# A decoder layer on one core: GpSimd's constants of the later stages are filled in its waits for scans instead of between a group's decays and its keys

**Profiler page.** One profiled execution on the slowest core, in us unless ns is written; L12 is line 12 of the kernel. 1 busy time (PEld: TensorE's weight loads), 2 busy tenths in 40 slices (PEclk: granted clock), 3 DMA queues, 4 the chain that ended last, 5 costly groups with the idle time before them and its releaser, 6 DMA issues.

```text
span 703.7 us, 16486 instructions
## 1 busy us (share of the span) xinstructions
PE 544.8 (77%) x4188; PEld 434.6 (62%) x4188; DVE 445.2 (63%) x1601; ACT 416.1 (59%) x1223; POOL 390.7 (56%) x492
## 2 busy tenths in 40 slices
PE   5786887789878778789888546786878868767596
PEld 2464656567666556567665336676867767767464
DVE  6689999558766767666776776444444444444246
ACT  5577988258655556565655225556555655566427
POOL 5576564011456556555566667665655655656722
PEclk9889999779999989795976569998888898989899
DMA  5000100112222222222226555323222222221097
GB/s 195 16 19 28 40 2 13 32 36 54 72 70 77 73 72 76 68 76 66 61 64 190 171 139 134 108 83 84 78 70 70 78 77 77 73 70 47 19 332 266
DMA packets 86502, 59.42 MB, mean 84 GB/s; under 512 B 39052, under 2 KB 76946, under 8 KB 86192
## 3 DMA queue, kind: packets, MB, share of 16 engines
q1 hardware_dynamic: 76624, 41.33, 21.6%
q0 software_dynamic: 8672, 16.93, 7.2%
q10 hardware_dynamic: 1152, 0.53, 0.3%
HBM read 32.32 MB, written 23.22 MB: 79 GB/s over the span
## 4 chain that ended last, share of the span: by engine, by line
PE 35%; DVE 15%; issue 10%; another core or an unknown queue 5%; DMA 4%; ACT 3%; DVEq 3%; POOL 2%; SPq 0%; POOLq 0%; ACTq 0%
PE bank L990 10%; PE bank L1000 10%; PE bank L774 3%; DMA yin<-ys 3%; PE bank L791 3%; DVE wcur L1887 2%; DVE yout L1897 2%; DVEq L1885 2%; DVE mx L1631 2%; PE bank L903 2%; PE bank L979 1%; PE bank L800 1%; PE bank L812 1%; POOL bd L585 1%
## 5 line engine op out<-in xcount | busy, mean ns | idle before, releaser
L634 POOL DMA_INDIRECT ys<-yout,xin x143 | 146.7, 1026 | 92.0 <-DVE yout L1897 48.5
L607 POOL DMA_INDIRECT xs<-xrow,slots x128 | 128.8, 1006 | 74.7 <-issue 32.0
L990 PE MATMUL bank<-xinT,wcur 128*128 128x128 f32 x572 | 91.8, 311 | 49.6 <-DVE wcur L1887 37.7
L990 PEld LDWEIGHTS bank<-xinT,wcur 128*128 128x128 f32 x572 | 82.1, 220 | 59.0 <-ACT xinT L1325 39.0
L1334 ACT ACTIVATE hid<-bank,wcur 128x128 f32<-128x128 f32 x286 | 82.3, 380 | 50.5 <-PE bank L1000 29.6
L1887 DVE COPY wcur<-wall 128x642 f32 x143 | 68.0, 518 | 56.0 <-DVE yout L1897 37.2
L1631 DVE TENSOR_REDUCE mx<-bank 128x4 f16<-128x308 f32 x128 | 61.1, 477 | 49.8 <-PE bank L774 27.0
L1897 DVE SCALAR_TENSOR_TENSOR yout<-bank,xin,wcur 128x128 f32<-128x128 f32 x143 | 43.3, 343 | 75.1 <-PE bank L1000 54.4
L1000 PE MATMUL bank<-wcur,hid 128*128 128x128 f32 x572 | 88.1, 304 | 2.8 <-ACT hid L1334 2.3
L1000 PEld LDWEIGHTS bank<-wcur,hid 128*128 128x128 f32 x572 | 81.7, 220 | 3.4 <-ACT hid L1334 2.7
L1221 ACT ACTIVATE Ex<-bank 77x512 f32<-77x512 f32 x128 | 74.3, 587 | 11.7 <-PE bank L791 8.4
(11 more groups left out here) (243 smaller groups left out, 1234.5 us busy)
## 6 DMA issues: line engine op xcount, KB each, us to landing
xin<-xs SPq DMA_DIRECT2D x143, 65.0 KB
yin<-ys SPq DMA_DIRECT2D x16, 512.0 KB
qs<-qtrip SPq DMA_DIRECT2D x96, 32.0 KB
ys<-yout,xin POOLq DMA_INDIRECT x143
xTg<-xT_dram SPq DMA_DIRECT2D x8, 256.0 KB, 2.8
X<-x_dram SPq DMA_DIRECT2D x1, 2048.0 KB, 9.4
x1s<-X SPq DMA_DIRECT2D x32, 64.0 KB
qtrip<-qhl SPq DMA_DIRECT2D x32, 64.0 KB
```

The costliest lines, as they stand in the source:

```text
L607: pool.indirect_dma_start(words, bass.IndirectOffsetOnAxis(ap=slots[p][:, r:r + 1], axis=0), xrow[p][:, r, 0:RW], None).then_inc(s(f"scatt ...
L634: pool.indirect_dma_start(ys, bass.IndirectOffsetOnAxis(ap=xin[d][:, j, E:E + 1].bitcast(U32), axis=0), yout[d % WR][:, j, :], None, bound ...
L990: mm = pe.matmul(psH[d % 2][:, (j * NI + c) * P:(j * NI + c + 1) * P], wcur[d % WR][:, j, c * P:(c + 1) * P], xinT[d % 2][:, j * P:(j + 1) ...
```

**Starting point.**

| what | us |
|---|---|
| median of three executions | 707.55 (704.2 to 713.08) |
| the profiled execution, its own time | 705.44 |
| its span (first to last instruction) | 703.7 |
| mean granted clock | 0.86 |
| busy in the span: PE, DVE, ACT, POOL | 544.8, 445.2, 416.1, 390.7 |

**Modification.** GpSimd's fills are cut into four functions and put elsewhere; no fill is added, dropped or made of another size. `routing_constants` (11 fills, the second place of before) stands ahead of the decays of group 0. `cross_constants` (17 fills, the first place) stands after the keys of group 0, ahead of the decays of group 1. The third place is cut in two: `cross_first` and `cross_rings([0, 1])` (10 fills) after the keys of group 2, `cross_rings([2, 3])` (8 fills) after the keys of group 3. Ahead of the three latter places, GpSimd waits for the completion of its own key products of that group (`keys_ready`), and the waits for its own decays go. The decays of group g+1, which were the end of `first_part_step(g)`, are now called by the loop behind the fills. `setup_steps["cross"]` is taken after the keys of group 3, where before it stood ahead of them.

```diff
--- before.py
+++ after.py
@@ -521,58 +521,70 @@
                 level_keys(g, 1).then_inc(s("keys_ready"), 1)
                 level_keys(g, 2).then_inc(s("keys_ready"), 1)
                 level_keys(g, 3).then_inc(s("keys_ready"), 1)
+
+            def cross_constants():
+
+                done(pool.memset(ones16[:, :], 1.0))
+                done(pool.memset(ident16[:, :], 0.0))
+                keep(ident16[:, :], [[-1, P]], 0, 1, fill=1.0, op=ALU.not_equal)
+                done(pool.memset(thr[:, :], 1e9))
+                done(pool.memset(thr[MASK:MASK + 1, :], 0.5))
+                done(pool.memset(mult[:, :], -1.0))
+                done(pool.memset(mult[MASK:MASK + 1, :], MASKED))
+                done(pool.memset(bmask[:, :], 1.0))
+                keep(bmask[MASK:P, :], [[-1, QD]], -1, 1, op=ALU.is_equal)
+                done(pool.memset(bmask[MASK:MASK + 1, :], 1.0))
+                for blk in range(3):
+                    rows = bmask[32 * blk:32 * blk + 32, :]
+                    keep(rows, [[-DX, QD]], 0, 1)
+                    keep(rows, [[DX, QD]], DX - 1, -1)
+                done(pool.iota(iotaC[:, :], pattern=[[1, C]], base=0, channel_multiplier=0, allow_small_or_imprecise_dtypes=True))
+
+            def routing_constants():
+
+                done(pool.memset(upper16[:, :], 1.0))
+                keep(upper16[:, :], [[1, P]], -1, -1)
+                done(pool.iota(results[:, :, :], pattern=[[P * TOP, B], [1, TOP]], base=0, channel_multiplier=TOP))
+                done(pool.iota(capE[:, :], pattern=[[CAP, NE]], base=0, channel_multiplier=0, allow_small_or_imprecise_dtypes=True))
+                done(pool.iota(steps128[:, :], pattern=[[P, JT]], base=0, channel_multiplier=0, allow_small_or_imprecise_dtypes=True))
+                done(pool.iota(tile_no[:, :], pattern=[[1, NL_]], base=0, channel_multiplier=0, allow_small_or_imprecise_dtypes=True))
+                done(pool.memset(ones_e[:, :], 1.0))
+                done(pool.memset(pad[:, 0:E], 0.0))
+                done(pool.iota(pad[:, E:E + 1].bitcast(U32), pattern=[[1, 1]], base=NOWHERE, channel_multiplier=0))
+                done(pool.memset(pad[:, E + 1:RW], 0.0))
+                done(pool.iota(iotaE[:, :], pattern=[[1, NE]], base=0, channel_multiplier=0, allow_small_or_imprecise_dtypes=True))
+
+            def cross_rings(ring):
+
+                for p in ring:
+                    done(pool.memset(qs[p][MASK:MASK + 1, :, :], 1.0))
+                    done(pool.memset(src[p][MASK:P, :], 0.0))
+                    done(pool.memset(mv9[p][:, DX:KV], 1.0))
+                    done(pool.memset(w9[p][:, :], 0.0))
+
+            def cross_first():
+
+                for p in range(2):
+                    done(pool.memset(mx16[p][:, :, 0:1], 1.0))
+
+            routing_constants()
+            leaf_decay(0)
+            level_decay(0)
+            for g in range(NG):
+                first_part_step(g)
+                if g in (0, 2, 3):
+                    pool.wait_ge(s("keys_ready"), 4 * g + 4)
+                if g == 0:
+                    cross_constants()
+                if g == 2:
+                    cross_first()
+                    cross_rings([0, 1])
+                if g == 3:
+                    cross_rings([2, 3])
+                    setup_steps["cross"] = n
                 if g + 1 < NG:
                     leaf_decay(g + 1)
                     level_decay(g + 1)
-
-            leaf_decay(0)
-            level_decay(0)
-            first_part_step(0)
-            pool.wait_ge(s("decays"), 2 * 2)
-
-            done(pool.memset(ones16[:, :], 1.0))
-            done(pool.memset(ident16[:, :], 0.0))
-            keep(ident16[:, :], [[-1, P]], 0, 1, fill=1.0, op=ALU.not_equal)
-            done(pool.memset(thr[:, :], 1e9))
-            done(pool.memset(thr[MASK:MASK + 1, :], 0.5))
-            done(pool.memset(mult[:, :], -1.0))
-            done(pool.memset(mult[MASK:MASK + 1, :], MASKED))
-            done(pool.memset(bmask[:, :], 1.0))
-            keep(bmask[MASK:P, :], [[-1, QD]], -1, 1, op=ALU.is_equal)
-            done(pool.memset(bmask[MASK:MASK + 1, :], 1.0))
-            for blk in range(3):
-                rows = bmask[32 * blk:32 * blk + 32, :]
-                keep(rows, [[-DX, QD]], 0, 1)
-                keep(rows, [[DX, QD]], DX - 1, -1)
-            done(pool.iota(iotaC[:, :], pattern=[[1, C]], base=0, channel_multiplier=0, allow_small_or_imprecise_dtypes=True))
-            first_part_step(1)
-            pool.wait_ge(s("decays"), 2 * 3)
-
-            done(pool.memset(upper16[:, :], 1.0))
-            keep(upper16[:, :], [[1, P]], -1, -1)
-            done(pool.iota(results[:, :, :], pattern=[[P * TOP, B], [1, TOP]], base=0, channel_multiplier=TOP))
-            done(pool.iota(capE[:, :], pattern=[[CAP, NE]], base=0, channel_multiplier=0, allow_small_or_imprecise_dtypes=True))
-            done(pool.iota(steps128[:, :], pattern=[[P, JT]], base=0, channel_multiplier=0, allow_small_or_imprecise_dtypes=True))
-            done(pool.iota(tile_no[:, :], pattern=[[1, NL_]], base=0, channel_multiplier=0, allow_small_or_imprecise_dtypes=True))
-            done(pool.memset(ones_e[:, :], 1.0))
-            done(pool.memset(pad[:, 0:E], 0.0))
-            done(pool.iota(pad[:, E:E + 1].bitcast(U32), pattern=[[1, 1]], base=NOWHERE, channel_multiplier=0))
-            done(pool.memset(pad[:, E + 1:RW], 0.0))
-            done(pool.iota(iotaE[:, :], pattern=[[1, NE]], base=0, channel_multiplier=0, allow_small_or_imprecise_dtypes=True))
-            first_part_step(2)
-            pool.wait_ge(s("decays"), 2 * 4)
-
-            for p in range(2):
-                done(pool.memset(mx16[p][:, :, 0:1], 1.0))
-            for p in range(4):
-                done(pool.memset(qs[p][MASK:MASK + 1, :, :], 1.0))
-                done(pool.memset(src[p][MASK:P, :], 0.0))
-                done(pool.memset(mv9[p][:, DX:KV], 1.0))
-                done(pool.memset(w9[p][:, :], 0.0))
-            setup_steps["cross"] = n
-
-            for g in range(3, NG):
-                first_part_step(g)
 
             words = xs.rearrange("n w -> (n w)").unsqueeze(1)
```

**Predicted.** VectorE was taken to bound a group without fills at about 13.1 us, with late keys adding waits and collisions. Gains of 2.35 + 2.21 + 3.08 = 7.64 us less 0.8 gave 6.8 us: 699 us, range 694 to 706 us.

**After the run.** New time over old: 0.9888, so faster.

The changed kernel took 700.26 us in the median of 20 executions (697.59 to 705.56), the kernel before 708.22 us in the median of 20 (702.77 to 714.84). The ratio of the changed kernel to the one before is 0.9888, 95% interval 0.987 to 0.9907: 1.1% faster, some 8 us, and within two per cent, as forecast. Forecast were 699 us, a range of 694 to 706 us and a gain of 6.8 us. In a later session, in which both ran slower (medians of 708.05 and 716.78 us), the ratio was 0.9887, interval 0.9846 to 0.9928. The ratios leave out the executions that lie over 1.5% above the fastest of their kernel, so they are not quite the quotients of the medians.

A forecast was written before the change was run, and what follows sets the result against it.

The forecast's parts named there:

- What bounds a group: First part, between VectorE's scan starts: a group without fills is bounded by VectorE at about 13.1 us.
- Interval from 24.22 us: Between second and third scans: without 5.08 us of fills ahead of the keys, gain 0.6 + 1.75 = 2.35 us.
- the four pieces: VectorE's work from the cap on, behind the keys: back to late-group times, together 1.75 us.
- Interval from 39.37 us: Next interval, 15.30 us: falls to 13.09, gain 2.21 us, 1.10 us collision and the rest half-speed clock.
- Interval from 54.67 us: Next interval, 16.17 us: falls to 13.09, gain 3.08 us, carried by collisions, 2.48 us of it in Rq.
- The fills in their new places: Fills fit GpSimd's idle stretches but stand beside VectorE's caps of three groups: six caps wait, costing 0.8 us.
- Waits, counts and queues at nothing: GpSimd's new and dropped waits, the later setup_steps["cross"] count and the unchanged DMA queues: no cost or gain.
- The gain passes through: Behind the first part all waits are relative to its end, so its net 6.8 us reaches the whole time.
- rival 1: Clock falls anyway in the second interval and keys collide in the next: gain 4.6 us, 701 us, chance 0.18.
- Rival 2: Cross-attention stage: mean clock 0.84 instead of 0.86 gives 703.5 us, chance 0.13; the other way 694 us, 0.09.
- Rival 3: GpSimd's fills hold VectorE's first instructions, caps and query sides for their whole length: 710.6 us, chance 0.04.
- Rival 4: First part: the fills were hidden anyway, so nothing is gained: 705 to 707 us, chance 0.06.

The follow-up runs named there:

- cross_only: The kernel before with the 17 cross fills alone moved behind the keys of group 0; median 705.49 us, ratio 0.998.
- two_ee: The kernel before with two buffers of ee, so ScalarE's next exponential no longer waits for k; median 715.33 us, ratio 1.0026.
- routing_only: The kernel before with the 11 routing fills alone moved ahead of the decays of group 0; median 706.81 us, ratio 0.999.
- rings_only: The kernel before with the 18 fills of the third place alone moved behind the keys of groups 2 and 3; median 704.18 us, ratio 0.9957.
- spread: The changed kernel with one ring of four fills behind the keys of each of groups 2 to 5; median 702.02 us, ratio 0.992.
- probe: The changed kernel with five added memsets behind the keys of group 4 and five copies behind those of group 5; 701.99 us, one execution.
- cross_twice: The changed kernel with the 17 cross fills done twice in their new place; 704.03 us, one execution.

**Why the prediction was right.**

*What bounds a group.* Right: from the third scan on, with the clock at 1.00, the keys on time and no fill beside a cap, an interval is 13.08 to 13.17 us in every kernel.

*Interval from 24.22 us: 2.35 us forecast, 2.59 measured* (0.79 ahead of the cap for 0.6, 1.80 behind it for 1.75). Right in every step: the collision charged to the query sides (1.50 and 1.53 us), the cap at 34.4, the four pieces clear again. cross_only has this gain alone, and two_ee shows why the sum had to have both parts.

*Interval from 39.37 us: 2.21 forecast, 1.79 measured,* and the 0.42 us between them is the cap beside the rings, which the forecast booked apart. The size is right, two steps under it are not. First, half collision and half clock holds at the low clock alone (1.25 and 0.95 us by routing_only). The forecast read the collision from Rq, 3.86 against 2.76 us, and Qleaf escaped it only because VectorE was late; at the full clock the collisions are all of the 2.2 us (rings_only). Second, the reason given for the clock, TensorE's idle time ahead of the late exponential, did not hold. The clock held in rings_only with the wait in place; it fell within 35 to 44 us in cross_only, spread, probe, cross_twice and two_ee without it. What decides is open. Both traces of the kernel before had it and neither trace of the changed kernel, and that is luck as far as the traces go: with the clock of probe the interval takes 14.50 us, and the gain in it is 0.8 us and not 1.79. A low stretch costs an interval with its keys on time 1 to 2.5 us (14.05 us at 0.92, 15.64 at 0.81), and one with late keys from nothing (15.15 us) to about 1.

*Interval from 54.67 us: 3.08 forecast, 2.80 measured.* Right, collisions alone; 0.22 of the 0.28 us missing are the caps beside the rings.

*The fills in their new places: 0.8 us forecast, 0.65 measured* (0.43 + 0.22). The size came out, partly by luck: the forecast spread 0.14 us over each of six caps. In the runs the cross fills held none (the caps of group 1 took 0.41 and 0.70 us) and the rings three of four, by 0.41, 0.16 and 0.04 us. VectorE's zero fills at the start took 0.91 us each with routing fills beside them, as before: nothing, as taken.

*Waits, counts and queues at nothing:* right; in the group behind the last ring the interval is 13.15 us.

*The gain passes through.* The times bear it out: 7.18 us in the first part, about 8 us in the whole. The traces leave it open: from the last scan on the first pair lost 2.8 us again (7.0 us ahead at the last scan, 4.2 us at the end of the span), the second pair 2.0 us (10.3 and 8.3 us; 1.1 of the 10.3 us lie ahead of the second scan). Outside the last, slower session the part behind the last scan took 593.7 us in the mean of the five traces that still have fills between decays and keys (591.3 to 595.2), and 595.9 us in that of the four that have none there (593.5 to 597.6). Whether some 2 us are given back there is not settled, and neither is where: the mean clock from 157 to 384 us in the kernel before, and over the same length from 150 us in the changed one, is 0.86 in both.

*The rivals.* Half the gain (rival 1) rested on the clock falling and the keys colliding again; its gain of 4.6 us would be a ratio of 0.9935, outside the interval. Rival 2, the gain given back by the clock in the cross-attention stage, did not show there: its mean is unchanged. Rival 3, fills that hold VectorE for their whole length, had the mechanism right and the extent wrong: 0.65 of 12.88 us. The routing fills held nothing at the start, the cross fills stand mostly where VectorE is idle (2.62 us ahead of 22.12), and the rings, which only write, stand in part beside two-input instructions. The affine_selects that the prediction held against the rule of the port pair are no case against it, as shown above: it had left out who starts first. Rival 4, fills hidden anyway, fell with the first interval.

**What to carry to other kernels.**

Idle time of an engine says when it can take work, not where: filler belongs behind the last instruction that others wait for and ahead of the engine's own wait, and it must end before that wait does. Read the cost of a late engine in the neighbour's durations as well as in its idle time: here over half of it was VectorE's instructions getting longer beside GpSimd's, with no wait in the list. Where a stretch of low clock is part of a difference, take a second trace of both kernels before giving it a cause, and do not add its cost to that of a collision: an engine that is late for the one reason can miss the other.

**What the runs showed of the hardware.**

- Two of VectorE's two-input instructions of 128x256 float32 took 0.76 us in the clear and beside memsets, 1.53 us beside GpSimd's products and 1.47 us beside its copies. The cap of 128x1024 (one tensor and a scalar) was held by memsets too, 0.69 to 1.09 us, and a GpSimd memset beside caps grew from 0.16 to 0.60 us.
- Who starts first is not held: VectorE's pair at 32.09 us kept its 0.76 us, and GpSimd's affine_selects of 32x4 elements beside it and its neighbours took 0.37 to 0.39 us for 0.18. Qleaf (128x512), begun 0.04 us behind a GpSimd product, took 1.78 us for 0.70.
- The granted clock falls to half for 3 to 7 us at a time in the first part, at places that differ between executions and kernels. VectorE's interval is longer by 1 to 2.5 us when it does and the keys are on time; with late keys the intervals of 15.15 and 16.17 us did not care (15.15 at 0.86, 0.84 and 1.00; 16.18 to 16.20 at 0.92 to 0.98), but it was 17.00 us at 0.90.
